# Cross-attention and routed experts on one core: the probabilities P are split on their rows and turned by DMA, in place of TensorE's transposes

## The chip, the cores and the metric

The kernel runs on one core of one Trainium2 chip. The metric is the device time of one execution, in microseconds (us). The median of three runs before the change is 762.41 us (762.19 to 762.47). One further execution was taken under the profiler: it took 759.76 us, of which 758.0 us lie between its first and its last instruction (the span).

## The reference

The layer works on 16 sequences of 128 tokens with 256 channels. First it normalises x, attends with 16 heads of 64 channels to a second input of the same shape, and adds the result to x; then it normalises again, routes each token to 4 of 8 experts by a router, and adds the gated outputs of two-layer GELU experts.

```python
q = (layernorm(x) @ WQ.T + bq)      # 16 heads of 64
k, v = ctx @ WK.T + bk, ctx @ WV.T + bv
scores = q @ k.T / sqrt(64); scores = where(mask == 0, -2**15 + 1, scores)
alpha = softmax(scores)             # the P of this document
x = x + (alpha @ v) @ WO.T + bo
w, experts = top_k(softmax(layernorm(x) @ router), 4); w = w / sum(w)
x = x + sum over the 4 of w * (gelu(layernorm(x) @ up[e]) @ down[e])
```

## The kernel before

All products run in float16 pairs: a float32 operand is split into a high half (rounded to float16) and a low half (the rest), and a product is three matmuls, high by high, high by low and low by high (`three`, lines 521 to 525). So every operand of a product costs two passes: ScalarE copies out the high half, VectorE subtracts it from the value and writes the low half.

The attention works on pairs of sequences, i = 0 to 7. Each pair has four slots, g = 0 to 3, of four heads each; a step is the number 4 i + g. Each engine has its own function `slot(i, g)`, written out by hand in the order in which that engine executes it, and pairs 2 to 6 run in a hardware loop. There is no scheduler: engines meet by semaphores alone. The products of a step are spread over several slots:

- three slots ahead, `project` makes the step's Q (kind 0), K (kind 1) and V (kind 2); VectorE reads out Q (line 1148), ScalarE K (line 946) and the high half of V (line 951), VectorE the low half of V (`v_lo`, line 1143);
- in the step's own slot TensorE makes the scores (line 539), VectorE adds the mask and takes each row's least (`mask_scores`, line 1133, in two halves, b = 0 and b = 1 for the two sequences), and ScalarE takes the exponentials in place in the tile `probs` (line 915);
- one slot later, TensorE transposes P into PSUM in two halves (`p_transpose`, line 563), ScalarE copies out the high half (`probs_high`, line 924), VectorE writes the low half (`probs_low`, line 1116), and TensorE makes P V (`pv`); VectorE divides by the row sums and moves the result z to SBUF (`z_out`, line 1286);
- two slots later, z is transposed (line 555), split (lines 907 and 1116, `zt_hi` and `zt_lo`) and multiplied with WO (`wo`, zt in the operands).

Some slots carry more: g = 0 transposes the next pair's normalised x (`xn`, lines 1166 and 569) and computes token places (lines 1243 to 1264); g = 1 finishes a pair's residual and its statistics; g = 2 normalises it (`x2n`) and splits it into `x2h`, which SyncE turns by a transposing DMA into `x2t` (line 437); g = 3 multiplies `x2t` with the router (`logits`), ranks experts (lines 1214 to 1226) and collects token lists (line 1270). GpSimd builds one-hot rows for these lists (`find_rows`, line 394, and `find_blocks`), the mask penalty (line 1696) and low halves of expert weights and of the context (lines 1708 and 1701). SyncE issues all loads and the transposing DMAs from one queue, in the order of `trip(i)`. After the attention, gathered tiles of 256 or 128 tokens run through the experts; their first gather stands behind GpSimd's last `find_blocks`, and each gathered tile is turned by a transposing DMA (line 449).

The functions that the change touches:

Of the kernel before, what the change touches and what calls it, by code (L numbers as in the profile page):

```python
# [25 lines left out]
P = 128  # L26
# [13 lines left out]
HG = 4  # L40
# [39 lines left out]
SPLIT_USES = ("z", "p0", "p1", "xn")  # L80
# [4 lines left out]
def bank_uses(i, group):  # L85


    if isinstance(i, int) and i == PAIRS:
        return (["z", "p0", "p1"], ["z"], ["ranks"],
                ["logits", "last_ranks", "list", "last", "table0", "table1", "table2"])[group]  # L90
# [3 lines left out]
    if real(i, group - 1):  # L94
        uses += ["p0", "p1"]
# [52 lines left out]
def xattn_ffn(nc, x, ctx_t, mask, attn_w, bq_t, bk_t, bv_t, bo, router, expert_w, out):  # L148
# [11 lines left out]
    with ctx:  # L160
# [125 lines left out]
        probs_flat = probs[:, :, :, :, :].rearrange("p s b h k -> p (s b h k)")  # L286
        act_f = probs_flat[:, 0:1024].rearrange("p (s n t) -> p s n t", s=2, n=2)
        act_hi = probs_flat[:, 1024:2048].bitcast(F16).rearrange("p (q n t) -> p q n t", q=4, n=2)
        act_lo = pt[:, :, :, :, :].rearrange("p a b h k -> p (a b h k)").rearrange("p (q n t) -> p q n t", q=4, n=2)
# [43 lines left out]
        exp_done = sem("exp_done")  # L333
        inv_done = sem("inv_done")
# [79 lines left out]
        def _(sp):  # L414
# [37 lines left out]
            def trip(i):  # L452
                if real_pair(i, 2):
# [3 lines left out]
                    sp.wait_ge(ctx_ready, i + 2)  # L457
                    apart(sp)
                    sp.dma_start(ctxt[:, :, :], ctx_rows[:, :, bass.ds((i + 2) * TOK, TOK)]).then_inc(ctx_loaded, 16)
                if real_pair(i, -1):  # L460
# [3 lines left out]
                if real_pair(i, 2):  # L464
                    sp.wait_ge(penalty_ready, i + 2)
                    apart(sp)
                    sp.dma_start(mask_in[:, :, :], two(mask_rows, i + 2)).then_inc(mask_loaded, 16)
                if not isinstance(i, int) or i + 2 <= EARLY:
                    load_mat(i + 2)
# [32 lines left out]
            trip(0)  # L502
            with sp.Fori(1, PAIRS - 2) as i:
                trip(i)
            for i in range(PAIRS - 2, PAIRS):
                trip(i)
# [13 lines left out]
        def _(pe):  # L520
# [1357 lines left out]
```

## Time and profile before

| what | value |
|---|---|
| median of 3 runs | 762.41 us |
| profiled execution | 759.76 us, span 758.0 us |
| TensorE matmul busy | 688.1 us (91%) |
| VectorE / ScalarE / GpSimd busy | 451.2 / 440.4 / 334.1 us |
| mean granted TensorE clock | 0.986 of full speed |
| DMA | 63.42 MB in 77718 packets |
| chain that ended last | TensorE 74%, VectorE 11%, ScalarE 6%, issue 5% |

Busy time counts from an instruction's start to its end, and neighbouring instructions of one engine overlap; so what one instruction costs is best read as the distance from its start to the next one's start. In a timeline row the first number is the start in us from the span's beginning and the second the duration; a bracket at the end gives idle time of the engine before the row and what ended it. The granted clock is 1.00 at 2.4 GHz and 0.50 at 1.2 GHz. The chain's shares tell which engine released the next step, which is more than busy time does: in the attention TensorE, VectorE and ScalarE hand work to each other several times a slot.

### The profile page before, as it was taken

To read this page: it belongs to the slowest core of one execution; us is meant where nothing else is said; L and a number is where in the kernel's file an instruction comes from. 1 tells how busy PE (TensorE), PEld (TensorE's weight loads), DVE (VectorE), ACT (ScalarE), POOL (GpSimd) and SP (SyncE) were. 2 spreads that over 40 slices of the span, in tenths; PEclk is the share of its full clock that TensorE was granted. 3 is DMA by queue.
4 is the path that set the end of the run, shared out by engine and by line. 5 is a ranking of instruction groups with operands and counts; after the bars stand their busy time and mean duration, and the time that the engine had idled before them with its cause. 6 is when DMAs were issued, how large, how long until landed. Compare 5 with 4: busy or idle time off the path is not lost.

```text
span 758.0 us, 21875 instructions
## 1 busy us (share of the span) xinstructions
PE 688.1 (91%) x7117; PEld 600.8 (79%) x7118; DVE 451.2 (60%) x1409; ACT 440.4 (58%) x1141; POOL 334.1 (44%) x359
## 2 busy tenths in 40 slices
PE   4889989899898989776999999999999999999995
PEld 3668878778787878665888888888888888888874
DVE  4768888888878788883568655444443333333322
ACT  4667877777777868562574555455544444444332
POOL 3103134737372928172554455345435544544422
PEclk9999999999999999998999999999999999999999
DMA  8400212131312112022765655466345533543531
GB/s 292 146 16 19 102 46 104 36 111 35 111 35 97 48 55 55 1 57 56 166 133 123 139 88 118 118 139 132 61 70 83 78 62 68 83 74 46 62 57 22
DMA packets 77718, 63.42 MB, mean 84 GB/s; under 512 B 50176, under 2 KB 72448, under 8 KB 75488
## 3 DMA queue, kind: packets, MB, share of 16 engines
q1 hardware_dynamic: 62880, 35.68, 18.4%
q0 software_dynamic: 13632, 18.62, 16.0%
q10 hardware_dynamic: 1152, 8.39, 3.2%
q8 instruction: 35, 0.57, 0.3%
q14 instruction: 19, 0.16, 0.1%
HBM read 37.77 MB, written 13.50 MB: 68 GB/s over the span
## 4 chain that ended last, share of the span: by engine, by line
PE 74%; DVE 11%; ACT 6%; issue 5%; DMA 2%; SPq 0%; DVEq 0%; POOLq 0%; POOL 0%; ACTq 0%
PE bank L523 23%; PE bank L525 22%; PE bank L524 22%; PE bank L563 3%; PE bank L539 2%; ACT probs L915 2%; DVE probs L1133 1%; DVE xn L1166 1%; ACT v_hi L951 1%; DVE zt_lo L1116 1%; PE bank L555 1%; ACT e_w L946 1%; ACT pt L924 1%; PE bank L569 1%; DVE e_w L1148 1%
## 5 line engine op out<-in xcount | busy, mean ns | idle before, releaser
L523 PE MATMUL bank<-moving,e_w 128*128 128x256 f16 (+1 forms) x880 | 234.4, 269 | 15.6 <-issue 5.7
L525 PE MATMUL bank<-moving,e_w 128*128 128x256 f16 (+1 forms) x880 | 234.5, 268 | 0.0
L524 PE MATMUL bank<-moving,e_w 128*128 128x256 f16 (+1 forms) x880 | 233.9, 268 | 0.0
L1494 DVE TENSOR_TENSOR pt<-probs 128x512 f16<-128x512 f32 (+1 forms) x156 | 100.5, 644 | 216.1 <-ACT probs L1063 216.1
L1062 ACT ACTIVATE probs<-bank 128x512 f16<-128x512 f32 (+1 forms) x156 | 87.2, 559 | 212.2 <-PE bank L525 211.2
L1805 POOL DMA_INDIRECT out<-y_rows,place_id x71 | 114.7, 1616 | 182.8 <-DVE y_rows L1503 151.5
L523 PE MATMUL bank<-e_w,probs 128*128 x568 | 155.0, 273 | 0.0
L524 PE MATMUL bank<-e_w,probs 128*128 x568 | 155.0, 273 | 0.0
L525 PE MATMUL bank<-e_w,pt 128*128 x568 | 154.8, 273 | 0.0
L523 PEld LDWEIGHTS bank<-moving,e_w 128*128 (+1 forms) x880 | 86.6, 98 | 31.9 <-issue 20.3
L915 ACT ACTIVATE probs<-probs,low 128x128 f32<-128x128 f32 x256 | 99.2, 391 | 7.3 <-DVE low L1133 7.3
L525 PEld LDWEIGHTS bank<-moving,e_w 128*128 (+1 forms) x880 | 86.7, 98 | 11.1 <-issue 0.3
L524 PEld LDWEIGHTS bank<-moving,e_w 128*128 (+1 forms) x880 | 86.8, 99 | 9.2
L1063 ACT ACTIVATE probs<-bank 128x512 f32<-128x512 f32 (+1 forms) x156 | 86.4, 554 | 0.0
L1794 POOL DMA_INDIRECT rows_in<-normed,place_id x71 | 73.6, 1037 | 26.1 <-issue 23.6
L524 PEld LDWEIGHTS bank<-e_w,probs 128*128 128x128 f16 x568 | 55.5, 98 | 7.9
L523 PEld LDWEIGHTS bank<-e_w,probs 128*128 128x128 f16 x568 | 55.5, 98 | 7.6 <-issue 0.2
L1686 POOL TENSOR_SCALAR ve<-mv 128x2 f32<-128x2 f32 x16 | 3.9, 243 | 130.7 <-DVE mv L1161 129.9
L924 ACT ACTIVATE pt<-bank 128x512 f16<-128x512 f32 x64 | 37.7, 589 | 39.5 <-PE bank L563 39.5
L525 PEld LDWEIGHTS bank<-e_w,pt 128*128 128x128 f16 x568 | 55.6, 98 | 5.8
L1133 DVE CUSTOM_DVE_ANT_0 probs<-bank,penalty 128x128 f32<-128x128 f32 x256 | 58.4, 284 | 1.4 <-PE bank L539 1.2
L394 POOL TENSOR_SCALAR e_w<-row_number,slot_float 128x128 f16<-128x128 f16 x96 | 57.7, 622 | 1.1 <-POOL slot_float L390 1.1
(218 smaller groups left out, 1320.2 us busy)
## 6 DMA issues: line engine op xcount, KB each, us to landing
stage<-in_expert_w SPq DMA_DIRECT2D x8, 1024.0 KB, 4.9
stage<-in_expert_w ACTq DMA_DIRECT2D x8, 1024.0 KB, 7.4
e_w<-in_attn_w SPq DMA_DIRECT2D x3, 768.0 KB, 8.1
rows_in<-in_x SPq DMA_DIRECT2D x8, 256.0 KB, 4.6
rows_in<-in_ctx_t SPq DMA_DIRECT2D x8, 256.0 KB, 2.7
x_res<-in_x SPq DMA_DIRECT2D x8, 256.0 KB, 2.9
out<-x SPq DMA_DIRECT2D x8, 256.0 KB, 2.2
normed<-x2h SPq DMA_DIRECT2D x8, 256.0 KB, 2.3
```

Source lines behind the costliest of these rows:

```text
L394: found = engine.tensor_scalar(in_row[:, n, :], row_number[:, :], slot_row[:, n:n + 1], None, ALU.is_equal)
L523: pe.matmul(dst, left_hi, right_hi, start=first, stop=False, skip_group_check=check)
L524: pe.matmul(dst, left_hi, right_lo, start=False, stop=False, skip_group_check=check)
L525: return pe.matmul(dst, left_lo, right_hi, start=False, stop=last, skip_group_check=check)
L915: act.activation(probs[:, par, b, j, :], probs[:, par, b, j, :], ACT.Exp, bias=low[:, par, n:n + 1], scale=-1.0, accum_out=total[:, par, n ...
L924: act.activation(pt_hi[:, b, :, :].rearrange("p a b -> p (a b)"), trans_bank[t_bank(i, g, f"p{b}")][:, :], ACT.Copy).then_inc(t_hi_done, 1)
L1062: act.activation(act_hi[:, q, :, 0:width], flat, ACT.Gelu_apprx_tanh, scale=1.0 / W_SCALE).then_inc(gelu_hi_done, 1)
L1063: act.activation(act_f[:, q % 2, :, 0:width], flat, ACT.Gelu_apprx_tanh, scale=1.0 / W_SCALE).then_inc(gelu_done, 1)
L1133: dve.tensor_tensor_reduce(out=probs[:, par, b, j, :], in0=src, in1=penalty[:, b, :], scale=1.0, scalar=MASKED, op0=ALU.add, op1=ALU.min, ...
L1494: dve.tensor_tensor(act_lo[:, q, :, 0:width], act_f[:, q % 2, :, 0:width], act_hi[:, q, :, 0:width], ALU.subtract).then_inc(act_ready, 1)
L1794: pool.indirect_dma_start(out=gathered[:, t % 2, sub, :], out_offset=None, in_=normed[0:tokens(t), :], in_offset=bass.IndirectOffsetOnAxis ...
L1805: pool.indirect_dma_start(out=out_flat[0:tokens(t), :], out_offset=bass.IndirectOffsetOnAxis(ap=place_id[:, places(t) + sub:places(t) + su ...
```

## The change

P is no longer transposed on TensorE. In the step's own slot ScalarE writes the high half of P, on its rows, from the tile `probs` into a float16 tile `halves`, and VectorE subtracts it from `probs` and writes the low half beside it; both read SBUF alone. SyncE then turns each sequence's 128 x 1024 float16 values by one transposing DMA (two per step, 64 in all) into one of two operand tiles `pt`, for even and odd steps; `pv` in the next slot waits for these DMAs (`p_turned`). `probs` now holds one step in place of two. `p_transpose` and its PSUM banks go. VectorE's `probs_low` now stands ahead of `z_out` (b = 0) and behind `v_lo` (b = 1); ScalarE's order in a slot, SyncE's `trip` (now cut into slots) and GpSimd's order are rewritten around it.

```diff
-        probs = sb("probs", [P, 2, 2, GH, SEQ], F32)
-        pt = sb("pt", [P, 2, 2, GH, SEQ], F16)
-        pt_hi, pt_lo = pt[:, 0, :, :, :], pt[:, 1, :, :, :]
+        probs_area = sb("probs_area", [P, 2, 2 * GH * SEQ], F32)
+        probs = probs_area[:, 0, :].rearrange("p (b h k) -> p b h k", b=2, h=GH)
+        halves = probs_area[:, 1, :].bitcast(F16).rearrange("p (b s h k) -> p b s h k", b=2, s=2, h=GH)
+        pt_even = sb("pt_even", [P, 2 * 2 * GH * SEQ], F16)
+        pt = [flat.rearrange("p (b s h q) -> p b s h q", b=2, s=2, h=GH)
+              for flat in (pt_even[:, :], e_w[:, SHARED - 1, 0, :])]
...
+            def turn_probs(i, g):
+                n = HG * i + g
+                for b in range(2):
+                    sp.wait_ge(p_split, 2 * n + b + 1)
...
+                    sp.dma_start_transpose(pt[g % 2][:, b, :, :, :].rearrange("p s h q -> p (s h) q"),
+                                           halves[:, b, :, :, :].rearrange("p s h k -> p (s h k)")).then_inc(p_turned[b], 16)
...
+            def slot(i, g):
...
+                if g == 1 and real_pair(i, -1) and (not isinstance(i, int) or i + 1 <= EARLY):
+                    load_mat(i + 1)
+                turn_probs(i, g)
...
+                if g == 2 and real_pair(i, -1):
                     halves_out(i)
...
-            def p_transpose(i, g, b):
-                dst = open_t(i, g, f"p{b}")
-                pe.wait_ge(exp_done, 8 * (HG * i + g - 1) + 4 * b + 4)
-                for j in range(GH):
-                    last = pe.transpose(dst[:, j * SEQ:(j + 1) * SEQ], probs[:, (g - 1) % 2, b, j, :], ident[:, :])
...
-                    pe.wait_ge(t_lo_done, t_use(i, g, f"p{b}") + 1)
+                    pe.wait_ge(p_turned[b], 16 * (HG * i + g))
...
             def probs_high(i, g, b):
-                act.activation(pt_hi[:, b, :, :].rearrange("p a b -> p (a b)"), trans_bank[t_bank(i, g, f"p{b}")][:, :],
-                               ACT.Copy).then_inc(t_hi_done, 1)
+                act.activation(halves[:, b, 0, :, :], probs[:, b, :, :], ACT.Copy).then_inc(p_hi_done, 1)
...
             def probs_low(i, g, b):
-                t_low(i, g, f"p{b}", pt_hi[:, b, :, :].rearrange("p a b -> p (a b)"),
-                      pt_lo[:, b, :, :].rearrange("p a b -> p (a b)"))
+                dve.wait_ge(p_hi_done, 2 * (HG * i + g) + b + 1)
+                apart(dve)
+                dve.tensor_tensor(halves[:, b, 1, :, :], probs[:, b, :, :], halves[:, b, 0, :, :],
+                                   ALU.subtract).then_inc(p_split, 1)
...
+                if g == 1 and lists:
+                    find_rows(pool, i - 2, 0, 4)
+                if g == 2 and lists:
+                    find_rows(pool, i - 2, 8, 4)
+                if g == 3 and lists:
+                    find_blocks(pool, i - 2)
+                if g == 1 and lists:
+                    find_rows(pool, i - 2, 4, 4)
+                if g == 2 and lists:
+                    find_rows(pool, i - 2, 12, 4)
...
-                    find_rows(pool, i - 2)
-                    find_blocks(pool, i - 2)
```

VectorE at the end of slot g = 1 and the beginning of g = 2 in the loop, before the change (z_out, the statistics bn and mv, v_lo, then the first mask of the next slot):

```order
L1286 TENSOR_TENSOR z<-bank,inv 128x512
L1154 BN_STATS bn<-x 128x6 x2
L1158 ISA
L1161 BN_AGGR mv<-bn 128x2 x2
L1142 REGISTER_ALU
L1143 SCALAR_TENSOR_TENSOR v_lo<-bank,v_hi 128x2x256
L1133 ISA probs,low<-bank,penalty 128x128
L1133 ISA low 128x1
```

The same place after the change, where L1277 is the low half of P for b = 1:

```order
L1289 TENSOR_TENSOR z<-bank,inv 128x512
L1154 BN_STATS bn<-x 128x6 x2
L1158 ISA
L1161 BN_AGGR mv<-bn 128x2 x2
L1142 REGISTER_ALU
L1143 SCALAR_TENSOR_TENSOR v_lo<-bank,v_hi 128x2x256
L1275 REGISTER_ALU
L1277 TENSOR_TENSOR probs_area<-probs_area 128x512
L1128 ISA
L1133 ISA probs_area,low<-bank,penalty 128x128
```

The low half of P has moved from the middle of the slot to the place between v_lo and the next slot's mask; the other one (b = 0) stays in the middle, ahead of z_out.

ScalarE in slot g = 0, from the copy of the transposed x (moving) to the high half of V, before:

```order
L907 ACTIVATE moving<-bank 128x512
L914 REGISTER_ALU
L915 ACTIVATE probs,total<-probs,low 128x128
L914 REGISTER_ALU
L915 ACTIVATE probs,total<-probs,low 128x128
L950 REGISTER_ALU
L951 ACTIVATE v_hi<-bank 128x2x256
```

and after, where L935 is the high half of P for b = 1 and L942 the scaling of an expert's weights:

```order
L917 ACTIVATE moving<-bank 128x512
L924 REGISTER_ALU
L925 ACTIVATE probs_area,total<-probs_area,low 128x128
L924 REGISTER_ALU
L925 ACTIVATE probs_area,total<-probs_area,low 128x128
L935 ACTIVATE probs_area<-probs_area 128x512
L940 ISA
L942 ISA
L942 ACTIVATE stage<-stage 128x512
L960 REGISTER_ALU
L961 ACTIVATE v_hi<-bank 128x2x256
```

Two copies now stand between the last exponential and the high half of V in this slot; before, the scaling stood ahead of the K copies.

SyncE's queue around the turning of x2 in slot g = 2, before:

```order
L462 DMA x_res<-in_x 128x2x256
L437 DMA_TRANSPOSE x2t<-x2h 128x8x128
L439 ISA
L439 DMA normed<-x2h 128x2x512
L467 ISA
L467 DMA mask_in<-in_mask 128x2x128
```

and after, where the two DMAs of L467 turn the halves of P of this step:

```order
L488 DMA x_res<-in_x 128x2x256
L459 ISA
L462 REGISTER_ALU
L467 DMA_TRANSPOSE pt_even<-probs_area 128x8x128
L459 REGISTER_ALU
L467 DMA_TRANSPOSE pt_even<-probs_area 128x8x128
L440 DMA_TRANSPOSE x2t<-x2h 128x8x128
L442 ISA
L442 DMA normed<-x2h 128x2x512
```

The turning of x2 now stands behind both turnings of P, each of which waits for VectorE's low half.

## Rows read from the trace of the kernel before

**Rows 1.** Stretches: us, busy by engine (x count), clock, DMA share, GB/s
```profile
204.43:244.67 40.24, 36.17 (x440) 31.90 (x439) 34.16 (x130) 30.29 (x101) 21.58 (x30) 1.00 0.22 68
...
400.00:500.00 100.00, 98.10 (x924) 87.22 (x923) 56.31 (x144) 55.72 (x83) 47.62 (x36) 1.00 0.58 121
```

**Rows 2.** Timeline of TensorE, slot g = 1 and the next scores
```profile
234.73 1.16 PE L539 MATMUL bank<-e_w 64*128 64x128 f32 x16
...
236.31 0.60 PE L563 MATMUL bank<-ident,probs 128*128 128x128 f32 x4
...
239.43 0.28 PE L523 MATMUL bank<-e_w,zt_hi 128*128 128x256 f16 x1 [1.21 <-DVE zt_lo L1116]
...
240.75 0.60 PE L563 MATMUL bank<-ident,probs 128*128 128x128 f32 x4
241.19 0.27 PE L523 MATMUL bank<-moving,e_w 128*128 128x256 f16 x1
...
244.60 0.60 PE L539 MATMUL bank<-e_w 64*128 64x128 f32 x6
```

**Rows 3.** Timeline of VectorE from slot g = 2 to the next g = 1
```profile
206.28 0.28 DVE L1133 CUSTOM_DVE_ANT_0 probs<-bank,penalty 128x128 f32<-128x128 f32 x1
...
207.11 0.69 DVE L1116 TENSOR_TENSOR zt_lo<-bank,zt_hi 128x512 f16<-128x512 f32 x1
...
214.48 0.69 DVE L1143 SCALAR_TENSOR_TENSOR v_lo<-bank,v_hi 128x512 f16<-128x512 f32 x1 [0.96 <-ACT v_hi L951]
215.09 0.28 DVE L1133 CUSTOM_DVE_ANT_0 probs<-bank,penalty 128x128 f32<-128x128 f32 x1
...
226.36 0.28 DVE L1133 CUSTOM_DVE_ANT_0 probs<-bank,penalty 128x128 f32<-128x128 f32 x1
...
231.47 1.20 DVE L1166 TENSOR_SCALAR xn<-rows_in,mv,rs 128x256 f32<-128x256 f32 x2
...
236.11 1.20 DVE L1264 TENSOR_TENSOR picked_sum<-picked_sum,picked 128x8 f16<-128x8 f16 x2
...
237.85 0.28 DVE L1133 CUSTOM_DVE_ANT_0 probs<-bank,penalty 128x128 f32<-128x128 f32 x1
```

**Rows 4.** Timeline of ScalarE at the end of slot g = 2
```profile
212.09 0.63 ACT L968 ACTIVATE x2h<-y_bias 128x512 f16<-128x512 f32 x1
212.62 0.82 ACT L946 ACTIVATE e_w<-bank,bk_col 128x256 f32<-128x256 f32 x2
...
213.86 0.59 ACT L951 ACTIVATE v_hi<-bank 128x512 f16<-128x512 f32 x1
```

**Rows 5.** Line 437: issue of its transposing DMAs, least/median/most ns, then landing
```profile
L437 SPq DMA_TRANSPOSE x2t<-x2h x8: 1243/1244/1342, 93.6 to 370.1; - x8
...
DMA to landing us min/median/max: 3.1/3.1/3.9
```

**Rows 6.** Lines 1217 and 1172 on VectorE: least/median/most ns of one
```profile
L1217 DVE SCALAR_TENSOR_TENSOR tied<-lead,tie x8: 282/931/942, 103.5 to 392.0; 128x128 f32<-128x128 f32 x8
...
L1172 DVE TENSOR_TENSOR x2h<-y_bias,x2h x8: 682/777/780, 92.9 to 366.7; 128x512 f16<-128x512 f32 x8
```

**Rows 7.** Stretches of one us around three pauses of TensorE
```profile
111.00:112.00 1.00, 0.20 (x2) 0.20 (x3) 1.00 (x5) 0.00 (x0) 0.27 (x1) 1.00 0.00 0
114.00:115.00 1.00, 1.00 (x12) 0.85 (x11) 0.52 (x4) 0.49 (x1) 0.00 (x0) 0.50 0.95 401
225.00:226.00 1.00, 0.11 (x1) 0.11 (x2) 0.96 (x4) 0.00 (x0) 0.00 (x0) 1.00 0.00 0
```

**Rows 8.** Timelines: TensorE at 42 us; GpSimd and TensorE after the attention
```profile
42.51 0.19 PE L523 MATMUL bank<-v_hi,pt 128*128 128x64 f16 x1 [3.25 <-DVE pt L1116]
...
327.68 9.63 POOL L394 TENSOR_SCALAR e_w<-row_number,slot_float 128x128 f16<-128x128 f16 x16 [0.18 <-POOL slot_float L390]
...
341.99 1.24 POOL L1794 DMA_INDIRECT rows_in<-normed,place_id  x1 [0.42 <-issue]
...
349.67 0.39 PE L523 MATMUL bank<-moving,e_w 128*128 128x256 f16 x1 [4.43 <-DMA moving<-rows_in]
```

More of the change, by code:

```diff
@@ L88, in bank_uses @@
     if isinstance(i, int) and i == PAIRS:
-        return (["z", "p0", "p1"], ["z"], ["ranks"],
+        return (["z"], ["z"], ["ranks"],
                 ["logits", "last_ranks", "list", "last", "table0", "table1", "table2"])[group]
@@ L333, in xattn_ffn @@
         exp_done = sem("exp_done")
+        p_hi_done, p_split = sem("p_hi_done"), sem("p_split")
+        p_turned = [sem(f"p_turned{b}") for b in range(2)]
         inv_done = sem("inv_done")
@@ L501, in _ @@
             sp.dma_start(mask_in[:, :, :], mask_rows[:, 2:4, :]).then_inc(mask_loaded, 16)
-            trip(0)
-            with sp.Fori(1, PAIRS - 2) as i:
-                trip(i)
+            for i in range(2):
+                for g in range(HG):
+                    slot(i, g)
+            with sp.Fori(2, PAIRS - 2) as i:
+                for g in range(HG):
+                    slot(i, g)
             for i in range(PAIRS - 2, PAIRS):
-                trip(i)
+                for g in range(HG):
+                    slot(i, g)
             sp.wait_ge(proj_full, 3 * STEPS)
@@ L599, in pv @@
                         v = slice(h * DK, (h + 1) * DK)
-                        last = three(z_bank[:, (GH * b + j) * DK:(GH * b + j + 1) * DK], pt_hi[:, b, j, :],
-                                     pt_lo[:, b, j, :], v_hi[:, b, v], v_lo[:, b, v], True, True)
+                        last = three(z_bank[:, (GH * b + j) * DK:(GH * b + j + 1) * DK], part[:, b, 0, j, :],
+                                     part[:, b, 1, j, :], v_hi[:, b, v], v_lo[:, b, v], True, True)
                     last.then_inc(pv_done, 1)
@@ L977, in slot @@
                 late = g == 0 and "ranks" in bank_uses(i, g)
[L978 to L981 removed]
                 if real(i, g):
[L983 to L988 removed]
+                    exponentials(i, g, 0)
                 if real(i, g + 3) and late:
                     keys_read_out(HG * i + g + 3, (g + 3) % HG)
[L991 to L992 removed]
                 if real(i, g):
                     exponentials(i, g, 1, range(0, GH // 2))
+                    probs_high(i, g, 0)
                 if "xn" in bank_uses(i, g) and late:
@@ L1001, in slot @@
                     t_high(i, g, "xn", xnt_hi[:, :, :].rearrange("p c (b t) -> p c b t", b=2))
+                if real(i, g + 3) and not late:
+                    keys_read_out(HG * i + g + 3, (g + 3) % HG)
+                if real(i, g):
+                    probs_high(i, g, 1)
                 if g == 2 and real_pair(i, -1):
                     x2_high(i)
-                if real(i, g + 3) and not late:
-                    keys_read_out(HG * i + g + 3, (g + 3) % HG)
-                if made(i) and not late:
+                if made(i):
                     mat_scale(i, g, 1)
@@ L1014, in slot @@
                     act.activation(weight[:, :, :], shifted[:, :, :], ACT.Exp, scale=1.0 / W_SCALE).then_inc(gates_exped, 1)
-                if made(i) and not late:
+                if made(i):
                     mat_high(i, g, 1)
@@ L1079, in _ @@
             z_high(0)
-            for b in range(2):
-                probs_high(PAIRS, 0, b)
             gelu(0, 0)
@@ L1343, in slot @@
                     mask_scores(i, g, 0)
-                if real(i, g - 1) and places:
-                    probs_low(i, g, 0)
                 if next_x:
@@ L1646, in _ @@
             t_low(PAIRS, 0, "z", zt_hi[:, :, :, :], zt_lo[:, :, :, :])
-            for b in range(2):
-                probs_low(PAIRS, 0, b)
             inverse(PAIRS, 0)
@@ L1731, in slot @@
                     mask_penalty(i + 1)
+                if g == 1 and real_pair(i, -1):
+                    rstd(mv2, ve2, rs2, mv2_done, ve2_done, rs2_done, i - 1)
                 if g == HG - 1 and real_pair(i, 1):
```

92 lines of the change are left out of this document (37 added, 55 removed).

## The prediction, made before the changed kernel ran

> **What bounds the kernel now.** I read the stretches first [rows 1]. In the experts, 400 to 500 us, TensorE is busy for 98.10 of 100 us: nothing in the change shortens that work, and what the attention wins or loses is passed on. In a steady pair of the attention (40.24 us, repeated for pairs 2 to 6) TensorE is busy 36.17 us, VectorE 34.16, ScalarE 30.29. No engine is full, so I went on to the timelines, to see who waits for whom in a slot.
>
> On TensorE the slot g = 1 starts at 234.73 [rows 2]. Scores and the transpose of z take until 236.31 (1.58 us), the first transposes of P 0.44, the Q products 1.32 (as long as the 12 matmuls of WO, 239.43 to 240.75). Then it waits 1.21 us for zt_lo of VectorE. The second transposes of P take 0.44 (240.75 to 241.19), and the next scores start at 244.60.
>
> On VectorE the masks start at 206.28 (g = 2), 215.09 (g = 3), 226.36 (g = 0), 237.85 (g = 1) and, 40.24 us after the first, 246.52 [rows 3]. So mask to mask is 8.81, 11.27, 11.49 and 8.67 us. Between two masks runs a loop: mask, zt_lo, WO, K products, P V, V products, high half of V on ScalarE, v_lo, next mask. It is this loop, not busy time, in which the change has to be costed.
>
> **The change, part by part.** The profiled execution took 759.76 us, 2.65 less than the median of the runs; I work out the change against it and carry it to 762.41.
>
> *What goes.* Two groups of four transposes, 0.44 us each, from TensorE in every step: 32 x 0.88 = 28.2 us if all of it were on the path. ScalarE's and VectorE's copies of P stay in number and only change their source; a copy from SBUF costs ScalarE 0.53 (212.09 to 212.62 [rows 4]), and a VectorE instruction of this width 0.61 (214.48 to 215.09 [rows 3]).
>
> *What comes into the loop.* The low half for b = 1 now stands between v_lo and the next mask. For g = 1 to g = 2: mask to WO 1.58 (237.85 to 239.43), WO to the next scores 5.17 less the 0.44 of a transpose = 4.73, 0.10 to the high half of V, 0.62 until v_lo (213.86 to 214.48 [rows 4]), v_lo 0.61, low half 0.61: 8.25, against 8.67. Only one of the two transposes lay in this loop, and 0.61 comes back in its place. The other 0.44 stood beside the wait of 1.21 us, which it only lengthens by going.
>
> For g = 2 to g = 3: the same 8.25. ScalarE has 0.53 for the high half of P and 0.53 for x2h between the K copies and the high half of V, which makes it 0.2 late. x2_low, with two inputs in SBUF, can meet GpSimd's find_blocks, now moved there: I take 0.4. Sum 8.9, against 8.81.
>
> For g = 3 to g = 0: the low half adds 0.61. The tied step (931 ns, but 282 at least [rows 6]) moves away from GpSimd's weight subtraction and loses 0.65. TensorE reaches the logits about 0.9 us earlier, but x2t is now issued behind both turnings of P, 1.24 us later than the low half, and lands 3.1 us after its issue [rows 5]: 0.3 of a wait. I take 11.1, against 11.27.
>
> For g = 0 to g = 1: the two low halves and a wait leave the front of the slot, and xn starts 1.76 us earlier than 5.11 us after the mask (226.36 to 231.47). Behind it ScalarE is late. The K products end 2.8 us after the mask (WO starts with it, then twice 1.32); K copies of 0.72, two exponentials of 0.39 and the high half of 0.53 end at 5.0, the low half at 5.6, z_out at 6.5, and the small steps in between reach picked_sum at about 8.75. There GpSimd's context subtraction runs, and the two picked_sum steps took 1.20 us before [rows 3]. With it, v_lo and the second low half end at 11.3, without it at 10.5. I take 10.9, against 11.49.
>
> Sum of a steady pair: 8.25 + 8.9 + 11.1 + 10.9 = 39.15, a gain of 1.1 us.
>
> *What the gain brings with it.* In slot g = 1 TensorE is ready for WO 2.9 us after its scores start (1.58 + 1.32), and its scores start 6.6 us after the mask of g = 0 (xn ends at 4.5, and the transposes of x, V products and ranks take 2.1). zt_lo is there at 10.9 + 1.58. The pause grows from 1.21 to 12.5 - 9.5 = 3.0 us. A pause that ended at 111.80 (0.20 us busy in the stretch from 111) was followed by half clock, 0.50, which is 1.2 GHz, at 114 to 115; a pause as long as 1.6 us around 225 was not [rows 7]. At half clock every product of slot g = 1 lies on the loop; about 1.4 us are lost each time (some 3 us of work at half speed, part of it in the pause). I give the fall 2 in 3: 1.1 - 0.9 = 0.2 us a steady pair, 1 us for five pairs.
>
> *The DMAs.* K products, P V and V products take 3.41 us (241.19 to 244.60 [rows 2]); with 1.32 for either product, P V has 0.7, or 0.35 for each b. So P V for b = 1 starts 4.5 us after the mask (1.58 + 1.32 + 1.32 + 0.35), and the low half ends where the mask starts. Issue and landing take 3.1 us, 3.9 at most [rows 5]. The cover is 0.6 to 1.4 us; if it goes, each us of lateness is a us in every slot. In g = 1 a load of 1 MB is issued ahead of the first turning only, and this one's result is wanted a slot later.
>
> *Start and end.* At 42.51 P V waited 3.25 us for the low half of P, which stood behind a long weight subtraction [rows 8]; the low half now stands ahead of it: 1.5 us, until VectorE's Q read-out waits in its turn. The eight slots of pairs 0 and 1 lose about 0.2 each: 1.5 us. In pair 7, without projections, I find no net gain (0 within 1). At the end of the attention the first gather waited on GpSimd until 341.99, behind 9.63 us of find_rows, and TensorE 4.43 us for the tile [rows 8]. Half of find_rows now runs a slot earlier, so the gather is 4.8 us earlier; the turning of the tile then stands behind the last turning of P, and 3 of the 4.43 us are won.
>
> Sum: 1 + 1.5 + 1.5 + 3 = 7 us: 753 for the profiled execution, 755.5 for the median of runs; I say 756. The ends of this case: no fall of the clock and no meeting with GpSimd gives 5 x 1.5 + 6 = 13.5 less (749), a fall in every pair 5 x -0.3 + 4 = 2.5 less (760).
>
> *Two inputs in SBUF.* The tied step took 931 ns in most pairs and 282 where nothing was in its way; x2h 777 against 682 beside find_rows [rows 6]. The Trainium skill ("SBUF — State Buffer", Who interferes with whom) states that a VectorE instruction with two SBUF inputs is locked out by a GpSimd instruction that reads SBUF until that one ends, and one with a single SBUF input is not. It speaks against this change, since all 64 low halves pass from one SBUF input to two; the trace agrees. By the rows of x2h my sum holds 0.1 for most of them; by the rule with the longest partners it is the third rival below.
>
> **The rivals.**
>
> *TensorE's time comes back in full.* If the loop has more slack than I read, for instance since v_lo is not late any more, each slot is shortened by both transposes: 32 x 0.88 = 28 us, 734. For it: 90% busy TensorE [rows 1]. Against it: the wait for zt_lo in front of WO [rows 2], which does not shorten.
>
> *The turning is late (slower).* The place is P V in the next slot. The loop through it is landing L, P V of b = 1 0.35, V products and their end 1.40, 0.72 to v_lo, v_lo 0.61 and low half 0.61: L + 3.7. It decides from L = 5.0, where it reaches 8.67. At L = 5.5, as two turnings and a load in one queue might make it, a plain slot is 9.2: 5 us in the steady pairs, 3 in pairs 0 and 1, 4.5 in pair 7, less the 4.5 won at start and end: 8 us more, 770. For it: 64 turnings on a queue that held 8 of them in the attention. Against it: 3.9 us at most so far, and a DMA share of 0.22 [rows 1, 5].
>
> *GpSimd's lock (slower).* If in every steady pair one low half on the loop meets a weight subtraction as the tied step did, but from its beginning (up to three times the 0.65 us), 2 us a pair are added: 10 us, 765. Against it: in my walk the long GpSimd instructions lie where VectorE has one SBUF input.
>
> *It nets out.* The fall of the clock in every pair and a late gather together leave less than 1.5 us: 762.
>
> **How the numbers follow.** My forecast 0.47, full return 0.14, nets out 0.13, turning late 0.17, lock 0.09. A measurement of this kernel tells about 0.2%, 1.5 us, from no change. Faster: 0.44 of the forecast's 0.47 and the 0.14, 0.58. Within: 0.03 and 0.12, 0.15. Slower: 0.27, with 0.01 of the netting. The forecast's own range is 749 to 760. For 8 in 10 the range reaches into the full return down to 744 and into the late turning up to 769; beyond lie some 0.10 below and 0.09 above.
>
> **What would show it.** The low half of P: 0.6 us a piece, with its sources in SBUF, more where GpSimd runs. Mask to mask on VectorE near 8.25, 8.9, 11.1 and 10.9. TensorE's pause ahead of WO in g = 1 at 2 to 3 us, and 0.50 in the granted clock behind it. Landing of the turnings at 3 to 4 us, and no wait of P V on them. The first gather about 5 us nearer to the last scores. The prediction is wrong if TensorE waits for a turned P in most slots, if a steady pair is shorter than 38 us, or if it is longer than 40.6.

## The result and the profile after

The change made the kernel slower: 776.67 us (median of four runs, 772.77 to 780.51) against 762.30 for the kernel before in the same comparison (761.71 to 762.47), a ratio of 1.0191 (95% interval 1.0148 to 1.0234). I had forecast 756 in a range of 744 to 769. The profiled execution took 776.56 us, its span is 774.8.

The expert part did not change. Two stretches, a steady pair (slot g = 0 of pair 3 to that of pair 4) and 100 us of the experts, stand against [rows 1]; columns are stretch, length, busy time (and instructions) of TensorE, its weight loads, VectorE, ScalarE and GpSimd, granted clock, DMA share, GB/s:

```profile
155.88:196.47 40.59, 34.34 (x405) 29.41 (x405) 35.10 (x130) 30.89 (x100) 23.23 (x30) 0.96 0.53 119
400.00:500.00 100.00, 98.17 (x934) 87.48 (x932) 59.24 (x165) 58.54 (x87) 48.76 (x37) 1.00 0.61 126
```

TensorE is busy 1.8 us less in the pair, as the transposes are gone, and the pair is still 0.35 us longer. The first product of the experts starts at 366.38, and before at 349.67 [rows 8]: 16.7 of the span's 16.8 us arise ahead of it. The first mask of each slot on VectorE divides them up (us):

| part | before | after | difference | forecast |
|---|---|---|---|---|
| until the first mask | 28.48 | 29.55 | +1.1 | start and pairs 0, 1: -3.0 |
| pair 0 | 38.89 | 41.42 | +2.5 | |
| pair 1 | 37.92 | 41.67 | +3.8 | |
| pairs 2 to 6 | 203.88 | 210.88 | +7.0 | -1.0 |
| pair 7, to its last mask | 25.31 | 29.16 | +3.9 | 0 |
| last mask to first expert product | 15.19 | 13.70 | -1.5 | -3.0 |

Slot by slot, in the steady pairs, the steps from mask to mask are (before: 11.49, 8.67, 8.81, 11.27 [rows 3]):

| pair | g0 to g1 | g1 to g2 | g2 to g3 | g3 to g0 | sum |
|---|---|---|---|---|---|
| 2 | 12.40 | 8.37 | 10.01 | 12.46 | 43.24 |
| 3 | 11.75 | 8.37 | 9.12 | 11.35 | 40.59 |
| 4 | 11.75 | 9.92 | 9.04 | 11.33 | 42.04 |
| 5 | 11.75 | 8.37 | 10.05 | 11.32 | 41.49 |
| forecast | 10.9 | 8.25 | 8.9 | 11.1 | 39.15 |

Three of the four steps come close to the forecast in the pairs where nothing else happens. The first does not come close in any pair, and the other three are at times longer by 0.9 to 1.6 us. Slot g = 0 of pair 4 shows the first; timeline rows of VectorE, then of GpSimd (start, duration, engine, line, operation; idle time and its end in brackets):

```profile
196.47 0.28 DVE L1133 CUSTOM_DVE_ANT_0 probs_area<-bank,penalty 128x128 f32<-128x128 f32 x1
199.78 2.38 DVE L1166 TENSOR_SCALAR xn<-rows_in,mv,rs 128x256 f32<-128x256 f32 x2
202.16 0.68 DVE L1277 TENSOR_TENSOR probs_area<-probs_area 128x512 f16<-128x512 f32 x1
205.80 0.36 DVE L1264 TENSOR_TENSOR picked_sum<-picked_sum,picked 128x8 f16<-128x8 f16 x2
206.70 1.59 DVE L1277 TENSOR_TENSOR probs_area<-probs_area 128x512 f16<-128x512 f32 x1
208.22 0.28 DVE L1133 CUSTOM_DVE_ANT_0 probs_area<-bank,penalty 128x128 f32<-128x128 f32 x1
...
198.88 0.72 POOL L1686 TENSOR_TENSOR rs<-ve,half 128x2 f32<-128x2 f32 x1
199.57 2.12 POOL L1706 TENSOR_TENSOR e_w<-stage,e_w  x1
206.59 1.15 POOL L1699 TENSOR_TENSOR moving<-rows_in,moving 128x512 f16<-128x512 f32 x1 [4.90 <-ACT moving L970]
207.69 0.67 POOL L393 CAST slot_float<-slot_parts 128x32 f32<-128x32 int32 x1
```

xn starts 3.31 us after the mask, and before it started 5.11 after it [rows 3]: the forecast start. But GpSimd starts its weight subtraction as soon as it has made rs, and xn waits for that same rs. Before, VectorE came to xn 1.4 us after the subtraction began, when two thirds of the subtraction were over. Now it comes 0.2 us after its beginning, and the first of the two xn instructions ends with the subtraction, at about 201.7. The second low half of P (1.59 us) meets the context subtraction in the same way; the picked_sum steps that met it before (1.20 [rows 3]) are now free (0.36).

The Trainium skill ("SBUF — State Buffer", Who interferes with whom) lists `tensor_scalar` among the operations that can enter a mode using both ports, in which GpSimd and VectorE shut each other out for a whole instruction. xn is one, and the trace agrees: 2.38 us here, 0.73 below where nothing runs beside it.

The second thing is the clock. TensorE's rows in the same two slots, and the stretches behind the second row:

```profile
202.22 0.66 PE L587 MATMUL bank<-ident,xn 128*128 128x128 f32 x4 [2.11 <-DVE xn L1166]
209.80 0.28 PE L548 MATMUL bank<-e_w,zt_hi 128*128 128x256 f16 x1 [2.52 <-DVE zt_lo L1116]
...
209.00:210.00 1.00, 0.20 (x2) 0.19 (x3) 1.00 (x6) 1.00 (x6) 1.00 (x3) 1.00 0.24 51
212.00:213.00 1.00, 1.00 (x7) 0.69 (x6) 0.79 (x2) 0.24 (x2) 1.00 (x3) 0.50 0.68 231
214.50:215.50 1.00, 1.00 (x23) 0.93 (x20) 0.50 (x1) 1.00 (x3) 0.00 (x0) 1.00 0.98 267
```

After the pause of 2.52 us ahead of WO the granted clock is 0.50, which is 1.2 GHz, from about 210.5 to 214.5, and the step is 9.92 us, not 8.37. Up to the first expert product there are 14 such falls to 0.50 (before: 4). TensorE has 15 pauses of 2.0 us or more there, and 14 of them have a fall in them or behind them. A pause of this length is likely to bring a fall and not certain to: the one at 202.22 was followed by none, nor were two of 3.25 us before the change, at 32.55 and 42.51, while one of 1.64 at 328.52 was.

### The profile page after: what moved, and what is told of

It is laid out like the page before. It is cut to its first block, busy times and chain, and to the rows that moved or that the text cites. A ratio compares the mean times of both kernels' runs of the same rounds, so it can differ in the third digit from the quotient of the medians.

```text
span 774.8 us, 21678 instructions
## 1 busy us (share of the span) xinstructions
PE 678.9 (88%) x6861; PEld 581.7 (75%) x6862; DVE 456.8 (59%) x1409; ACT 444.3 (57%) x1141; POOL 343.4 (44%) x359
## 3 DMA queue, kind: packets, MB, share of 16 engines
q10 hardware_dynamic: 1152, 8.39, 2.9%
## 4 chain that ended last, share of the span: by engine, by line
PE 66%; DVE 15%; issue 8%; DMA 5%; ACT 3%; SPq 1%; DVEq 1%; POOLq 0%; ACTq 0%
PE bank L548 22%; PE bank L550 21%; PE bank L549 20%; DVE probs_area L1277 3%; DVE probs_area L1133 3%; PE bank L564 2%; DMA e_w<-probs_area 2%; DVE zt_lo L1116 2%; DMA x2t<-x2h 2%; DVE xn L1166 2%; ACT v_hi L961 1%; SPq L467 1%; PE bank L587 1%; DVE bn L1154 1%; DMA moving<-rows_in 1%
## 5 line engine op out<-in xcount | busy, mean ns | idle before, releaser
L1494 DVE TENSOR_TENSOR pt_even<-probs_area 128x512 f16<-128x512 f32 (+1 forms) x156 | 100.4, 643 | 216.6 <-ACT probs_area L1065 216.5
L1064 ACT ACTIVATE probs_area<-bank 128x512 f16<-128x512 f32 (+1 forms) x156 | 87.2, 559 | 212.8 <-PE bank L550 212.8
L549 PE MATMUL bank<-e_w,probs_area 128*128 x568 | 155.1, 273 | 0.0
L548 PE MATMUL bank<-e_w,probs_area 128*128 x568 | 155.0, 273 | 0.0
L550 PE MATMUL bank<-e_w,pt_even 128*128 x568 | 154.8, 273 | 0.0
L925 ACT ACTIVATE probs_area<-probs_area,low 128x128 f32<-128x128 f32 x256 | 99.1, 389 | 27.2 <-DVE low L1133 27.1
L1065 ACT ACTIVATE probs_area<-bank 128x512 f32<-128x512 f32 (+1 forms) x156 | 86.5, 554 | 0.0
L549 PEld LDWEIGHTS bank<-e_w,probs_area 128*128 128x128 f16 x568 | 55.5, 98 | 8.3 <-issue 0.5
L548 PEld LDWEIGHTS bank<-e_w,probs_area 128*128 128x128 f16 x568 | 55.5, 98 | 7.6 <-issue 0.2
L550 PEld LDWEIGHTS bank<-e_w,pt_even 128*128 128x128 f16 x568 | 55.6, 98 | 5.8
L1133 DVE CUSTOM_DVE_ANT_0 probs_area<-bank,penalty 128x128 f32<-128x128 f32 x256 | 58.4, 282 | 1.1 <-PE bank L564 0.6
L1277 DVE TENSOR_TENSOR probs_area<-probs_area 128x512 f16<-128x512 f32 x64 | 51.4, 804 | 8.7 <-ACT probs_area L935 8.7
```

What stands on the lines that cost most here:

```text
L548: pe.matmul(dst, left_hi, right_hi, start=first, stop=False, skip_group_check=check)
L549: pe.matmul(dst, left_hi, right_lo, start=False, stop=False, skip_group_check=check)
L550: return pe.matmul(dst, left_lo, right_hi, start=False, stop=last, skip_group_check=check)
L925: act.activation(probs[:, b, j, :], probs[:, b, j, :], ACT.Exp, bias=low[:, par, n:n + 1], scale=-1.0, accum_out=total[:, par, n:n + 1]).t ...
L1064: act.activation(act_hi[:, q, :, 0:width], flat, ACT.Gelu_apprx_tanh, scale=1.0 / W_SCALE).then_inc(gelu_hi_done, 1)
L1065: act.activation(act_f[:, q % 2, :, 0:width], flat, ACT.Gelu_apprx_tanh, scale=1.0 / W_SCALE).then_inc(gelu_done, 1)
```

## The experiments

Theories: *lock* (GpSimd's instructions hold VectorE up, at new places), *clock* (longer pauses of TensorE bring falls of the clock), *longer loop* (the low half of P between v_lo and the mask), and *turning* (turned P comes late).

### GpSimd's subtractions moved within their slots, the clock, the loop: four single edits

**The weight subtraction behind xn.**

```diff
                 if g == 0 and real_pair(i, -1) and real_pair(i, 0):
+                    pool.wait_ge(p_split, 2 * (HG * i + g) + 1)
...
                     mat_low(i - 1, 2, 2)
```

> In the changed kernel xn takes 2.38 us in pairs 3 to 6 instead of 1.20, since it now begins as GpSimd's weight subtraction of 2.1 us begins. Here that subtraction waits for the low half of P for b = 0, so it stands behind xn. Theory lock: xn falls to 1.0 us or less, TensorE's pause ahead of the transposes of xn from 2.1 us to at most 1.1, the step from slot g = 0 to g = 1 from 11.75 us to 10.7 to 11.0, and the falls of the granted clock in g = 0 go; 0.8 to 1.0 us in each of seven pairs, 5 to 8 us in all, about 770. Rival, the longer loop (the low half of P ahead of the next mask, not xn, sets the slot): xn gets shorter and VectorE only waits elsewhere, within 1.5 us of the changed kernel.

Measured: 780.35 us, ratio to before 1.0236 (1.0203 to 1.0268), no better than the change itself. VectorE in slot g = 0 of pair 4, and GpSimd:

```profile
198.38 0.73 DVE L1166 TENSOR_SCALAR xn<-rows_in,mv,rs 128x256 f32<-128x256 f32 x2
201.77 1.98 DVE L1237 SCALAR_TENSOR_TENSOR gate<-chosen,inv_mass 128x16 f32<-128x16 f32 x1
203.67 0.68 DVE L1116 TENSOR_TENSOR moving<-bank,moving 128x512 f16<-128x512 f32 x1
...
201.59 2.13 POOL L1706 TENSOR_TENSOR e_w<-stage,e_w  x1 [3.40 <-DVE probs_area L1277]
```

xn is free as expected (0.73), but the step is 12.63 us, longer than 11.75. The subtraction now catches gate, an instruction on 16 columns, which takes 0.17 us elsewhere and here ends with the subtraction. Neither theory had this result. What counts here is which VectorE instruction stands in line while GpSimd runs, not how large it is.

**The context subtraction and find_blocks behind the second low half as well.**

```diff
                 if g == 3 and lists:
+                    pool.wait_ge(p_split, 2 * (HG * i + g))
...
                     find_blocks(pool, i - 2)
...
+                    pool.wait_ge(p_split, 2 * (HG * i + g) + 2)
...
                     ctx_low(i + 1)
```

> As the run before, and GpSimd's context subtraction (1.15 us) and find_blocks (up to 1.55 us) wait too, until the low half of P for b = 1 is done, so that no low half of P meets them: 0.5 to 1.0 us less in g = 0 of every pair and in g = 2 of four pairs. Theory lock: the low halves all take about 0.68 us, and the time falls by a further 5 to 8 us to about 763 to 766, the time before or a little above. Rival, the longer loop or the clock: less than 2 us beyond the run before.

Measured: 776.11 us, 1.0186 (1.0153 to 1.0219). The step g0 to g1 falls to 12.07 us, with 1.89 for gate still in it, but g3 to g0 grows to 12.60 from 11.33. There find_blocks, and with it a second weight subtraction behind it on GpSimd, now come later, and this one holds the low half of P for b = 0; pair 4 here, and the same low half in the changed kernel below the dots:

```profile
227.81 2.42 DVE L1277 TENSOR_TENSOR probs_area<-probs_area 128x512 f16<-128x512 f32 x1
227.56 2.13 POOL L1706 TENSOR_TENSOR e_w<-stage,e_w  x1
...
232.90 0.69 DVE L1277 TENSOR_TENSOR probs_area<-probs_area 128x512 f16<-128x512 f32 x1
```

So this run did not free VectorE either: it moved the lock from one slot to another, and its 776 us say nothing against the theory lock. Its rows say where to put the first subtraction: 12.07 less the 1.72 of gate is 10.35.

**Idle products in TensorE's pauses.**

```diff
+            def keep_busy(i, g, kind, count):
...
+                for _ in range(count):
+                    pe.matmul(trans_bank[1 - t_bank(i, g, kind)][:, 0:256], w_hi[:, 3, 0:P], w_hi[:, 3, 0:256], start=True, stop=True)
```

> The changed kernel, with idle products on TensorE in its pauses (16 ahead of the transposes of xn, 10 ahead of WO in g = 1 and g = 3, 4 in g = 2, 24 in pair 7; 0.11 us each at full clock), which write a bank that is overwritten later. Nothing else moves. Theory clock: of the 13 falls of the granted clock before the last slot's end (3 before the change) those of pairs 1 to 7 go, and the slots that were long by them get short (8.4 instead of 9.76 and 9.92, about 11.3 instead of 12.46): 5 to 8 us less, about 770. Rival, lock and loop: the falls lie where TensorE has slack, and the time stays within 2 us of the changed kernel or gets worse by the idle products.

Measured: 773.56 us, 1.0170 (1.0116 to 1.0223). In pairs 0 to 6 the clock stays at its upper level. A steady pair without a fall:

```profile
151.34:191.84 40.50, 37.18 (x445) 32.03 (x445) 34.97 (x131) 30.67 (x100) 23.14 (x30) 1.00 0.53 120
```

So the clock is not the main cause: holding it wins 3.1 of the 14.4 us, and even at the full clock a steady pair takes 40.50 us against 40.24 before. A single fall costs what the table above shows beside this run: 9.92 against 8.39 in g = 1 (1.5 us) and 12.46 against 11.37 in g = 3 (1.1). In g = 0 it costs nothing in pairs 3 and 5, where the step is 11.75 with a fall as it is in pair 4 without one, and 0.5 in pair 2 (12.40 against 11.92). Pair 0, which has no idle products, takes 38.32 here, without a fall, where the changed kernel had three falls and 41.42. Here 24 idle products in pair 7 ran into half clock and made it 2 us longer.

**The low half for b = 1 out of the loop.**

```diff
+                    if b == 1 and g == 2 and real_pair(i, -1):
+                        halves_out(i)
...
+                if real(i, g - 1):
+                    probs_low(i, g - 1, 1)
                 if real(i, g):
...
                     mask_scores(i, g, 1)
...
-                if real(i, g):
+                if isinstance(i, int) and HG * i + g == STEPS - 1:
                     probs_low(i, g, 1)
```

> The low half of P for b = 1 goes behind the mask for b = 0 and zt_lo of the next slot, so it no longer lies in the loop mask, zt_lo, WO, K products, P V, V products, v_lo, mask; its turning comes 1.5 us later, and x2t is issued ahead of it. Theory loop: every slot gets shorter by the 0.68 us and the pauses ahead of WO with it: up to 20 us in 31 slots, some given back to the turnings, whose cover goes (each turned P then lands 0 to 0.8 us late); 760 to 766. Rival, lock: g = 0 keeps its 11.75 us or nearly so, since xn still meets the weight subtraction; 2 to 4 us less, 773. Third, the turning takes the place: TensorE waits for turned P in most slots, no gain.

Measured: 780.46 us, 1.0230 (1.0186 to 1.0275): the third outcome. The waits (engine, line, what ended them; us in total, times, longest), here from 24 to 370 us, and in the changed kernel below the dots:

```profile
PE bank L548 <- DMA e_w<-probs_area: 30.5, 19, 3.3
PE bank L548 <- DMA pt_even<-probs_area: 14.7, 16, 4.8
...
PE bank L548 <- DMA pt_even<-probs_area: 2.5, 1, 2.5
PE bank L548 <- DMA e_w<-probs_area: 0.4, 1, 0.4
```

1.5 us later, the turned halves are late for TensorE 35 times, 45 us in all. In the changed kernel they are late twice, 2.9 us in all. So this place is too late for the low half, and *turning* is not the main part of what the change lost.

### The subtraction moved under the masks

```diff
-                if g == 0 and real_pair(i, -1) and real_pair(i, 0):
+                if g == 1 and real_pair(i, -1) and real_pair(i, 0):
                     mat_low(i - 1, 2, 2)
...
+                    pool.wait_ge(p_split, 2 * (HG * i + g) + 2)
...
                     ctx_low(i + 1)
```

> GpSimd's weight subtraction (2.1 us) leaves slot g = 0 for the start of g = 1, where VectorE has the masks, zt_lo and the Q read-out, each with one of its inputs in PSUM; the context subtraction waits for the low half of P for b = 1. When the subtraction stood behind xn, VectorE's gate, an instruction of 0.17 us, took 1.98 and the slot was 12.63 us, so moving the collision within g = 0 does not help. Theory lock: now xn takes 0.73, gate 0.17, both low halves 0.68, the step from g = 0 to g = 1 falls from 11.75 to about 10.35 us (12.07 of the run that also moved the context subtraction, less 1.72 of gate), a steady pair to 39.0 to 39.3 as forecast, 10 to 12 us in seven pairs: about 765 to 767. Rival, the clock: the slot is shorter on VectorE but the pauses ahead of WO grow by what is won and the granted clock falls more often; 770 or more. Rival, the longer loop: the step from g = 0 to g = 1 stays above 11.4.

Measured: 763.72 us (ten runs), 1.0025 (1.0007 to 1.0042): 13 us less than the changed kernel, from two moved instructions. Slot g = 0 of pair 4 and the beginning of g = 1, VectorE, then GpSimd, then TensorE:

```profile
192.37 0.73 DVE L1166 TENSOR_SCALAR xn<-rows_in,mv,rs 128x256 f32<-128x256 f32 x2
195.77 0.17 DVE L1237 SCALAR_TENSOR_TENSOR gate<-chosen,inv_mass 128x16 f32<-128x16 f32 x1
198.80 0.68 DVE L1277 TENSOR_TENSOR probs_area<-probs_area 128x512 f16<-128x512 f32 x1
201.05 0.29 DVE L1133 CUSTOM_DVE_ANT_0 probs_area<-bank,penalty 128x128 f32<-128x128 f32 x1
...
199.63 1.15 POOL L1699 TENSOR_TENSOR moving<-rows_in,moving 128x512 f16<-128x512 f32 x1 [7.45 <-DVE probs_area L1277]
200.74 2.14 POOL L1706 TENSOR_TENSOR e_w<-stage,e_w  x1
...
200.99 0.28 PE L548 MATMUL bank<-e_w,zt_hi 128*128 128x256 f16 x1 [2.43 <-DVE zt_lo L1116]
```

Both subtractions take as long as ever, and the masks beside them, whose scores come from PSUM, keep their 0.28 us. The step g0 to g1 is 10.34 us, a steady pair without a fall 38.98 (pair 3: 10.35, 8.33, 8.76, 11.54). What the lock theory expected is there, in every step of these pairs. The rival clock holds too: in pairs 2, 4 and 6 of this execution the pause ahead of WO in g = 1, as the 2.43 us above, brings a fall, and the step is 9.93 and not 8.33. In pairs 3 and 5 the same pause of 2.43 us brings none.

### The rest: clock, pair 7, load

Five runs build on that kernel. The first adds idle products (6 or 8 ahead of WO), an earlier x2t (first piece of the diff) and an order of pair 7 in which ScalarE's K copies stand behind its exponentials (second piece):

```diff
+                    if b == 1 and g == 2 and real_pair(i, -1):
+                        halves_out(i)
...
-                late = g == 0 and "ranks" in bank_uses(i, g)
+                late = g == 0 and "ranks" in bank_uses(i, g) and not (isinstance(i, int) and i == PAIRS - 1)
```

> As the run before, and three more edits: x2t is issued ahead of the turning of b = 1 (0.3 us in a pair), idle products on TensorE ahead of WO (6 in g = 0 and g = 2, 8 in g = 1 and g = 3, 8 in pair 7) to hold the granted clock, and ScalarE's K copies of pair 7 stand behind its exponentials. If lock and clock together are what the change lost, a steady pair is 38.8 to 39.2 without a fall, pair 7 falls from 29.2 to about 27, and the time is 756 to 760, my forecast. If the loop itself is longer than I worked out, 765 or more.

Measured: 752.45 us, 0.9883 (0.9845 to 0.9922): faster than the kernel before. Pairs 3 to 5 take 38.75 to 38.94 us. The earlier x2t was not run by itself.

The idle products alone:

> The changed kernel with the moved subtraction (763.7 us) and the idle products on TensorE alone, without the earlier x2t and the other order of pair 7. Theory clock: the falls in g = 1 go (9.92 to 8.35 us in three of five pairs), 12.31 in g = 3 goes to 11.4, 41.25 in pair 0 is left to chance; 6 to 8 us less, 756 to 758. Rival, x2t and pair 7 make the most of the 11 us that the run with all three edits won: 761 to 763.

Measured: 758.90 us, 0.9947 (0.9928 to 0.9966): 4.8 us for the clock, somewhat less than expected. The falls in g = 1 are gone (8.33 to 8.34 us in pairs 2 to 6). Its profiled execution is its slowest (764.15), with steps of 12.22 and 11.57 us from g2 to g3 in pairs 2 and 3.

The order of pair 7 alone:

> The changed kernel with the moved subtractions (763.7 us), and in pair 7 alone ScalarE's K copies behind its exponentials, as an edit by itself. In slot g = 0 of pair 7 the low half of P for b = 0, and all of VectorE behind it, waited 4.17 us for its high half, which stood behind K copies that waited for TensorE. Theory, this wait is what pair 7 lost: its three steps fall from 29.1 us to 25.3 to 26, 3 to 4 us of the time, about 760. Rival, pair 7 is long by its falls of the clock (pauses of 3 us ahead of WO): less than 1 us.

Measured: 759.49 us, 0.9952 (0.9921 to 0.9984): 4.2 us. The row of the low half in g = 0 of pair 7, in the changed kernel with the high halves of ScalarE ahead of it, and below the dots in this one:

```profile
328.00 0.84 ACT L956 ACTIVATE e_w<-bank,bk_col 128x256 f32<-128x256 f32 x2 [2.50 <-PE bank L550]
329.50 0.62 ACT L935 ACTIVATE probs_area<-probs_area 128x512 f16<-128x512 f32 x1
330.22 0.69 DVE L1277 TENSOR_TENSOR probs_area<-probs_area 128x512 f16<-128x512 f32 x1 [4.17 <-ACT probs_area L935]
...
313.27 0.69 DVE L1277 TENSOR_TENSOR probs_area<-probs_area 128x512 f16<-128x512 f32 x1 [0.83 <-ACT probs_area L935]
```

VectorE stood still 4.17 us for a high half queued behind K copies that waited for TensorE; the pair falls from 29.1 to 25.9 us.

The weight load behind the turnings:

```diff
+                turn_probs(i, g)
                 if g == 1 and real_pair(i, -1) and (not isinstance(i, int) or i + 1 <= EARLY):
                     load_mat(i + 1)
-                turn_probs(i, g)
```

> The changed kernel with the moved subtractions (763.7 us), and the 1 MB weight load of g = 1 issued behind the two turnings of P, as an edit by itself. Theory, the turnings that wait behind the load cost: 9.91 in g = 2 of pair 2 falls to 8.6, and in other executions 12.2 and 11.6; 1 to 4 us in all, 760 to 762.5. Rival, the load has time to drain in nearly all pairs: within 1 us.

Measured: 762.37 us (ten runs), 1.0008 (0.9979 to 1.0038). The step g2 to g3 is 8.5 to 8.8 in every pair from 1 to 6, as expected, but 1.3 us of the time are within the interval: not shown. That the mechanism exists, the changed kernel shows in pair 5, in the chain that ended last (start, length) and on ScalarE:

```profile
255.92 6.89 DMA e_w<-probs_area
262.84 0.63 ACT L935 ACTIVATE probs_area<-probs_area 128x512 f16<-128x512 f32 x1 [1.47 <-DMA e_w<-probs_area]
```

A turning behind the load landed after 6.9 us, and the next high half, which goes into the same place, waited for it 1.47 us. In pair 2 it waited 0.97 us; these are the two pairs in which g2 to g3 takes 10.0 us.

All these edits together (the moved subtractions, idle products, x2t, pair 7, load):

> The kernel with all edits (752.45 us), and the 1 MB weight load of g = 1 issued behind the two turnings of P instead of ahead of them. In pair 1 the turnings behind the load held ScalarE and TensorE up (slot g = 2 to g = 3 12.28 us instead of 8.5). Theory, the load delays turnings that share its queue: that slot falls to 8.5 or 9, and 0 to 0.8 us in g = 2 of later pairs; 747 to 750. Rival, the load then lands later than ScalarE scales it and delays v_hi: the same or slower, 752 to 756.

Measured: 752.10 us, 0.9881 (0.9844 to 0.9919), no gain over the run without the late load. The attention is 2.4 us shorter in the profiled executions (first expert product at 342.15 against 344.51), and the experts are longer by as much (409.0 against 406.3 us). Why, I did not find out.

### The same GpSimd edit without the change

```diff
-                if g == 0 and real_pair(i, -1) and real_pair(i, 0):
+                if g == 1 and real_pair(i, -1) and real_pair(i, 0):
                     mat_low(i - 1, 2, 2)
...
+                    pool.wait_ge(v_ready, HG * i + g + 4)
...
                     ctx_low(i + 1)
```

> The kernel before, with the one edit on GpSimd that moved the changed kernel from 776.7 to 763.7: the weight subtraction goes from g = 0 to the start of g = 1, and the context subtraction waits for v_lo. There xn took 1.20 and the two picked_sum steps 1.20 us beside GpSimd; free they take 0.73 and 0.36. Theory, the lock is worth far more after the change than before: at most 0.47 + 0.84 = 1.3 us in a pair come back, 9 us in seven pairs if VectorE sets that slot, 753 to 757. Rival, VectorE has slack there before the change (it waits 0.54 and 0.31 us for ScalarE in g = 0): 0 to 3 us, 759 to 762; then the change with the moved subtraction and this kernel differ by little, and turning by DMA is worth nothing by itself.

Measured: 751.76 us, 0.9850 (0.9834 to 0.9867), 10 us less than the kernel before and a little more than the theory's best. A steady pair of this kernel, then of the changed one with all edits, then xn and picked_sum in this kernel:

```profile
144.86:183.70 38.84, 36.14 (x439) 31.87 (x437) 32.76 (x131) 30.23 (x100) 21.50 (x30) 1.00 0.23 71
...
145.28:184.23 38.95, 35.66 (x435) 31.00 (x433) 33.35 (x131) 30.60 (x100) 23.36 (x30) 1.00 0.54 124
...
188.82 0.73 DVE L1166 TENSOR_SCALAR xn<-rows_in,mv,rs 128x256 f32<-128x256 f32 x2
192.99 0.36 DVE L1264 TENSOR_TENSOR picked_sum<-picked_sum,picked 128x8 f16<-128x8 f16 x2
```

The lock held the kernel before, too: with xn at 0.73 and picked_sum at 0.36 its g0 to g1 takes 10.2 us, not 11.49. That the lock is worth far more after the change did not come true: 10 us here, 13 there. So the lock is why the forecast's gain in g = 0 did not come, but it accounts for at most some 3 of the 14 us by which the change made the kernel slower.

With the lock out of both, the change still costs 12 us (763.7 against 751.8). A steady pair without a fall is then as long in one as in the other (38.98 and 38.84 us). The profiled executions differ in the falls of the clock (10 and 5 up to the first expert product) and in pair 7 (29.1 against 26.8 us), and the two edits that aim at these won 4.8 and 4.2 us. With all edits the changed kernel comes to 752.1, level with 751.8. But these further edits were made to the changed kernel alone: what idle products would win in the kernel before was not measured, so it is not shown that the change costs nothing on equal terms. Both beat the two kernels of this case, and the simpler of them does not turn P by DMA.

## Why the prediction was wrong, step by step

- **What bounds the kernel.** The loop from mask to mask, not busy time: right, and every run is read by it. The 40.24 us do not hold for pair 6, which takes 42.58 before the change; the sum uses differences only.
- **The low half in the loop, 0.61 us.** Right in free places: 0.60 from its start to the next one's (0.68 of duration). Steps g1 to g2 and g3 to g0 came at 8.37 and 11.33 (forecast 8.25 and 11.1), g2 to g3 at 9.04 to 9.12 (8.9), in slots with neither a fall nor a late turning.
- **g = 0 to g = 1, 10.9 us.** This is the step that failed: it came at 11.75 to 12.40, which is 5.4 of the 8 us by which pairs 2 to 6 missed the forecast. The walk moved xn 1.76 us forward, and it did move, but the walk let xn end 4.5 us after the mask, as long as before (1.20), and did not ask what GpSimd does at the new time. Since rs releases both, xn moved from the end of the weight subtraction to its beginning, took 2.38 and ended after 5.7. The second low half took 1.59 for 0.68. With both subtractions out of the way the step is 10.34, against the walk's 10.5 without the context subtraction, so the rest of the walk was sound.
- **Two inputs in SBUF.** The sum held 0.1 us for most low halves; over all 64 that is about what came (mean 0.80, median 0.68). The lock was a rival at 765 with a chance of 0.09, and the prediction argued against it that the long GpSimd instructions lie where VectorE has one SBUF input. xn has one, and is shut out all the same. The prediction gave the statement of the Trainium skill ("SBUF — State Buffer", Who interferes with whom) without its condition: the section states that a VectorE instruction with at most one SBUF input keeps clear of GpSimd only outside the modes that use both ports, and `tensor_scalar` can enter these. Moving the two subtractions won 13 us, the most of all single steps. By the rows the larger part is xn (1.65 us a pair, against 0.9 for the second low half), which the change does not touch; no run parts the two.
- **The fall of the clock.** The mechanism and the price were right (1.4 us forecast, 1.5 in g = 1), and with the lock gone also the place: g = 1 of three pairs in five, against 2 in 3. In the changed kernel the pause that waits for xn brings falls in g = 0, where they cost 0 to 0.5 us. What was missed is pairs 0, 1 and 7, in which 7 of the 14 falls lie.
- **The DMAs.** The cover is as thin as worked out: used up when the low half comes 1.5 us later, and enough as it stands. The turnings land after 3.0 to 3.1 us in the middle, 6.9 at most. That a turning behind the 1 MB load is wanted only a slot later was wrong: the next high half waits for it.
- **Start, pairs 0 and 1: 3 us won.** 7.4 were lost, by size the largest miss of the sum. At 43.85 P V waited 2.46 us for the turned P, where it had waited 3.25 for the low half. Pair 0 with its three falls is 3.1 us longer than without any, and in pair 1 xn meets the subtraction (12.18 us; 9.68 with it moved). Of the rest, 1.1 lie ahead of the first mask, which the first experiment, with the same code there, reaches at 28.59 instead of 29.55.
- **Pair 7: no gain, within 1 us.** 3.9 lost. I had costed ScalarE's copies at their duration and not looked what is queued ahead of them: in this pair K copies that wait for TensorE.
- **The end: 3 of the 4.43 us of the wait.** The first gather came 4.3 us nearer to the last slot's first mask (4.8 forecast), and the wait is 1.34 us, 3.1 less (the row below), but the whole way from the last mask is only 1.5 us shorter: TensorE has new pauses and a longer half clock ahead of that wait.

```profile
366.38 0.39 PE L548 MATMUL bank<-moving,e_w 128*128 128x256 f16 x1 [1.34 <-DMA moving<-rows_in]
```

What would have shown the prediction wrong, a steady pair over 40.6 us, came true in three of the four pairs 2 to 5, and the fourth takes 40.59. The wider scatter of the changed kernel (772.8 to 780.5 us) fits falls that come in one execution and not in the next, as in pair 0, whose code is the same in the changed kernel and in the first experiment: 41.42 with three falls there, 38.33 with none here. That they make the whole of it is argued, not shown.

## What to carry to other kernels

When a change moves an instruction in time, write down what GpSimd runs at the new time, and which instruction of VectorE would stand in line then, even if the change does not touch it. Put GpSimd's long reads of SBUF under VectorE work that reads PSUM. And before a change is credited or blamed, give the edit that mends it to the kernel before as well: here that edit alone won 10 us there, and showed that the lock was not what set the two kernels apart.

## What the runs showed of the hardware

A VectorE instruction of 128 x 16 values took 1.98 us instead of 0.17 when it stood beside a GpSimd subtraction of 2.13 us and ended with it: in these rows the wait follows from when GpSimd's instruction ends, and not from the size of the one that waits. A `tensor_scalar` with one tensor in SBUF was held as well (2.38 against 0.73), masks that read scores from PSUM and one tensor in SBUF were not (0.29 beside a subtraction of 2.14). A transposing DMA that landed after 3.1 us took 6.9 behind a 1 MB load in its queue.
